# Moving the output transposes on TensorE and the weight magnitudes on ScalarE inside the eight attention blocks

## The chip, the cores and the metric

The kernel runs on all 8 cores of one Trainium2 chip. Every core gets one of the 8 sequences (4096 tokens of 1024 features) and all the weights, and computes it alone: nothing is exchanged. The metric is the device time in microseconds of the slowest core, the median of several executions. The engines are TensorE (PE in the profile, its weight loads PEld), VectorE (DVE), ScalarE (ACT), GpSimd (POOL) and the DMA queues, of which SyncE (SP) issues most.

## The reference, cut

```python
xn = layernorm(x)                                  # (8, 4096, 1024)
# mixer: chunks of 64 tokens, real FFT along the chunk: 33 frequencies
Xh = rfft(chunks);  X_low, X_high = Xh[:, :, :4], Xh[:, :, 4:]
A_r = block_causal_attention(X_low.real, qw, kw, vw, ow)   # 256 rows, 16 heads, 4 kv heads
A_i = block_causal_attention(X_low.imag, ...)
#   scores = q k / 8, masked by chunk; p = softmax(scores); o = p v; o @ ow.T
H   = causal_conv(X_high) -> gelu -> pointwise;  A_high = H * gate + X_high
Y   = irfft(concat(alpha * A_low + (1 - alpha) * X_low, A_high))
# FFN with block floating point: every 32 values share one exponent, 3 mantissa bits
h   = gelu(quant(xn) @ quant(w_fc).T + b_fc)
g   = silu(quant(h) @ quant(w_proj).T + b_proj)
out = x + Y * g
```

The two FFN weights are quantised inside the kernel: 32 units of 128x2048 values, for each of which the largest magnitude of every block of 32 is found, the exponent is taken from it, and the values are rounded.

## The kernel before

The instruction streams of the five engines are written out by hand and run in that order; semaphores join them. Four stages follow each other on a core: the FFT as matmuls, the convolution and the pointwise matmuls, which last until about 340 us; the attention, to about 440 us; its output projection and the first FFN tiles, whose start depends on the last weight units; and the rest of the FFN to the end.

The attention has 8 blocks, b = 0 to 7: four with the real and four with the imaginary rows, each of 4 heads. For one block:

- `pe_scores(b)` on TensorE: 16 matmuls into the four banks of `psA`, in four groups `hb`; before each group it waits until ScalarE has read that bank for the block before (`s_exp`).
- `dve_max(b)` on VectorE: row maxima (`mx`, L1357 and L1358), then the negative bias `nb` (L1360).
- `act_exp(b)` on ScalarE: eight exponentials from `psA` to `Pex` (L1536, L1538).
- `pe_ptr(b)`: 12 transposes of `Pex` into `psB` (L746); `act_pt(b)`: ScalarE copies them to `PT` (L1547).
- `pe_pv(b)`: 12 matmuls of `PT` with the values into `psB` (L765 to L769).
- `dve_norm(b)`: VectorE takes the reciprocals `rc` (L1369) and writes the normalised output `Ob` (L1372).
- `pe_otr(b)`: four small transposes of `Ob` (L778); `act_ot(b)`: ScalarE copies them into the projection's operand, which lies in `qwA_sb` (L1557).

`pe_pv(b)` also waits for `act_ot(b-1)`, and `act_exp(b+1)` for `dve_max(b+1)`.

Into the same streams the quantisation of the weight units is woven. `n` is a unit's number in the order of work. SyncE loads its 1 MB into one of two halves of `wst` (`load_wu`, L558), as soon as VectorE has read unit n-2 out of it (`v_wfree`). `act_wab(n)` on ScalarE, called the magnitudes below, waits for that load (`wst_ld`) and writes absolute values in bf16 (L1593) into `wab` for even n and into `g32` for odd n (`g` in the profile). `dve_w` then works in three parts: part 0 the maxima over them (L1068, L1070), part 1 the scales and the rounding out of `wst` into `wq` (L1083), after which the half of `wst` is free, and part 2 the multiplication back (L1101). In block b, for b from 1 to 6, VectorE executes `dve_max(b+1)`, `dve_norm(b)`, part 2 of unit 18+b, and parts 0 and 1 of unit 19+b. The same queue of SyncE also stores the finished units and, every second block, loads 2 MB of finished weights into `WfcT` (L443). In blocks 1 and 3 ScalarE also executes `act_xn`, a normalisation of 128x1024 values (L1634).

After block 7 VectorE goes on with units 25 to 28. The FFN's second row of tiles starts on TensorE once `xqT_t` has been transposed by DMA, which waits for part 1 of unit 30.

Of the kernel before, what the change touches and what calls it, by code (L numbers as in the profile page):

```python
# [80 lines left out]
def build_program():  # L81
# [245 lines left out]
    def bankA(k, w=512):  # L327
        return psA.ap()[:, 512 * k:512 * k + w]
# [44 lines left out]
    def wstage(n):  # L373
        return wst.ap()[:, 2048 * (n % 2):2048 * (n % 2) + 2048]
# [7 lines left out]
    def wabs(n):  # L382
        if n >= NSP:
            return wqs(n)
        return g32.ap().bitcast(BF16) if n % 2 else wab.ap()
# [332 lines left out]
    def pe_scores(e, b):  # L718
        comp, tp = b // 4, b % 4
        if b == 0:  # L720
            e.wait_ge(s_q, 8)
            e.wait_ge(v_k, 2)
        for hb in range(4):
            if b >= 1:
                e.wait_ge(s_exp, 4 * b - 3 + hb)
            i = 2 * tp + hb // 2
            r = slice(64 * (hb % 2), 64 * (hb % 2) + 64)
            bk = bankA(hb)
            qa = 512 * i + 256 * comp
            ka = 512 * (i // 4) + 256 * comp  # L730
            e.matmul(bk[:, 0:128], QT.ap()[r, qa:qa + 128], KT.ap()[r, ka:ka + 128],
                     start=True, stop=False)
            e.matmul(bk[:, 0:128], I128b.ap(), maskb.ap(), start=False, stop=True)
            e.matmul(bk[:, 128:384], QT.ap()[r, qa + 128:qa + 256], KT.ap()[r, ka:ka + 256],
                     start=True, stop=False)
            last = e.matmul(bk[:, 256:384], I128b.ap(), maskb.ap(), start=False, stop=True)
        last.then_inc(t_sc, 1)

    def pe_ptr(e, b):
        e.wait_ge(s_exp, 4 * b + 4)  # L740
        if b == 0:
            e.wait_ge(v_k, 2)
        else:
            e.wait_ge(s_pt, b)
        for z in range(12):
            last = e.transpose(psB.ap().bitcast(BF16)[:, 128 * z:128 * z + 128],  # L746
                               Pex.ap()[:, 1536 * (b % 2) + 128 * z:
                                        1536 * (b % 2) + 128 * z + 128], I128b.ap())
        last.then_inc(t_tr, 1)
# [23 lines left out]
    def pe_otr(e, b):  # L773
        e.wait_ge(v_ob, b + 1)
        for qh in range(2):
            for i2 in range(2):
                c = 2 * (512 * (2 + qh) + 384) + 128 * i2
                last = e.transpose(psB.ap().bitcast(BF16)[:, c:c + 128],  # L778
                                   Ob.ap()[:, 256 * qh + 128 * i2:256 * qh + 128 * i2 + 128],
                                   I128b.ap())  # L780
        last.then_inc(t_ot, 1)
# [97 lines left out]
    def tensor_program(e):  # L879
        e.wait_ge(fp_ld, 16)  # L880
        for n in range(8):
            pe_dft(e, n)
        e.wait_ge(cst_ld, 16 * NCST)
        for g in range(4):
            for z in range(16):
                pe_conv(e, g, z)
                if z == 8 and g >= 1:
                    pe_gate(e, g)
                if z == (9 if g else 12):
                    pe_wtr(e, 4 * g)  # L890
            for q in range(4):
                k = 4 * g + q
                n = 8 * g + 8 + 2 * q
                if g == 0 and q == 0:
                    pe_gate(e, 0)
                    pe_pw(e, k, 0)
                    pe_gbc(e, k)
                else:
                    pe_gbc(e, k)
                    pe_pw(e, k, 0)  # L900
                if g < 3:
                    pe_dft(e, n)
                if q == 3 and g < 3:
                    pe_wtr(e, 4 * g + 3)
                    pe_dft(e, n + 1)
                pe_pw(e, k, 1)
                if q < 3 and g < 3:
                    pe_dft(e, n + 1)
                if q < (2 if g < 3 else 3):
                    if q == 0:  # L910
                        e.wait_ge(s_conv, 16 * g + 16)
                    pe_wtr(e, 4 * g + 1 + q)

        pe_qkv(e)
        pe_scores(e, 0)
        for b in range(8):
            if b + 1 < 8:
                pe_scores(e, b + 1)
            pe_ptr(e, b)
            pe_pv(e, b)  # L920
            pe_otr(e, b)
        pe_oproj(e)
        pe_ffn(e)

# [182 lines left out]
    def xs_q(n):  # L1107
        return xe.ap()[:, 1024 * n:1024 * n + 1024] if n < 4 else xa_t.ap()
# [434 lines left out]
    def act_pt(e, b):  # L1543
        e.wait_ge(t_tr, b + 1)
        if b >= 1:
            e.wait_ge(t_pv, b)
        e.copy(PT.ap(), psB.ap().bitcast(BF16)[:, 0:1536]).then_inc(s_pt, 1)  # L1547
# [37 lines left out]
    def act_wab(e, n):  # L1585
        e.wait_ge(wst_ld[n % 2], 16 * (n // 2 + 1))
        if n >= NSP:
            e.wait_ge(v_xfree, n - NSP + 1)
        elif n >= 18:
            e.wait_ge(v_wab, n - 17)  # L1590
        if n == 17:
            e.wait_ge(v_ghl, 4)
        e.activation(wabs(n), wstage(n), AF.Abs, scale=ABS_SC).then_inc(s_wab, 1)  # L1593
# [35 lines left out]
    def act_xn(e, n):  # L1629
        if n < 4:  # L1630
            e.wait_ge(xe_ld[n // 2], 32)
        else:
            e.wait_ge(xa_ld, 16 * (n - 3))
        e.activation(xs_q(n), xs_q(n), AF.Identity, bias=nmr_t.ap()[:, n:n + 1],  # L1634
                     scale=rstd_t.ap()[:, n:n + 1]).then_inc(s_xn, 1)
# [39 lines left out]
    def scalar_program(e):  # L1675
        act_xnb(e, 0)
        for n in range(8):
            if n + 1 < 8:
                act_xnb(e, n + 1)
            act_ev(e, n)  # L1680
            if n == 0:
                e.wait_ge(cst_ld, 16 * NCST)
                e.activation(alpha_th.ap(), alpha_t.ap(), AF.Tanh, scale=0.5).then_inc(s_al, 1)
            if n >= 4:
                for j in range(KS):
                    c = n + 8 * (j + KS)
                    last = e.activation(dwdg_ap(1, j, n), I128b.ap(), AF.Copy,
                                        scale=dw_t.ap()[:, c:c + 1])
                last.then_inc(s_dw, 1)
        for g in range(4):  # L1690
            for z in range(16):
                act_conv(e, g, z)
                if z == 6 and g < 3:
                    act_xnb(e, 8 * g + 8)
                    act_xnb(e, 8 * g + 9)
                if z == 9 and g >= 1:
                    act_gate(e, g)
                if z == (10 if g else 13):
                    act_wev(e, 4 * g)
            if g == 0:  # L1700
                act_gate(e, 0)
            for q in range(4):
                k = 4 * g + q
                n = 8 * g + 8 + 2 * q
                act_gbc(e, k)
                if g < 3:
                    act_ev(e, n)
                    if q < 3:
                        act_xnb(e, n + 2)
                if q == 3 and g < 3:  # L1710
                    act_wev(e, 4 * g + 3)
                if q == 2 and g == 3:
                    act_wab(e, 16)
                if g < 3:
                    act_ev(e, n + 1)
                    if q < 3:
                        act_xnb(e, n + 3)
                if q < (2 if g < 3 else 3):
                    act_wev(e, 4 * g + 1 + q)
        act_wab(e, 17)  # L1720
        for i in range(8):
            e.wait_ge(t_q, i + 1)
            e.copy(QT.ap()[:, 512 * i:512 * i + 512], bankA(i % 4)).then_inc(s_q, 1)
            if i == 1:
                act_wab(e, 18)
        act_wab(e, 19)
        act_xn(e, 0)
        act_xn(e, 1)
        act_exp(e, 0)
        for b in range(8):  # L1730
            act_pt(e, b)
            if b + 1 < 8:
                act_exp(e, b + 1)
            act_ot(e, b)
            act_wab(e, 20 + b)
            if b in (1, 3):
                act_xn(e, 2 + b // 2)
        e.wait_ge(v_al, 1)
        for mt in range(4):
            if mt == 2:  # L1740
                act_wab(e, 28)
            e.wait_ge(t_op, mt + 1)
            e.activation(Lo.ap()[:, D * mt:D * mt + D],
                         psA.ap()[:, 1024 * (mt % 2):1024 * (mt % 2) + 1024], AF.Copy,
                         scale=alpha_sg.ap()[:, 0:1]).then_inc(s_lo, 1)
        act_wab(e, 29)
        act_ffn(e)
# [76 lines left out]
```

## Time and profile before

| what | value |
|---|---|
| time before, median of 3 runs (lowest to highest) | 1382.71 us (1377.85 to 1383.37) |
| time of the profiled execution | 1385.32 us |
| span of the profiled core (4, the slowest) | 1383.7 us |
| spans of the eight cores | 1371.9 to 1383.7 us |
| PE busy, share of the span | 1252.6 us (91%) |
| DVE busy | 1019.7 us (74%) |
| ACT busy | 658.8 us (48%) |
| POOL busy | 58.1 us (4%) |
| DMA share and GB/s in slices 11 to 14 of 40 (380 to 519 us) | 0.7, 0.7, 0.9, 0.3; 267, 260, 296, 105 |

The page divides the span into 40 slices of 34.6 us. TensorE is busy in nine tenths or more of nearly every slice from 494 us on, and in 5 to 7 tenths of the slices of the attention, where its granted clock is 0.5 of full speed. Times below are microseconds from the start of the span of core 4 unless another core is named.

### The profile page before, as it was taken

What the parts mean: (1) busy time and instruction counts of PE and PEld (TensorE: products, weight loads), DVE (VectorE), ACT (ScalarE), POOL (GpSimd) and SP (SyncE); (2) the same over time, 40 slices, a digit from 0 to 9 for tenths busy, and PEclk for the clock granted to TensorE, in tenths of its full rate; (3) what the DMA queues carried; (4) which work ended last, traced back from release to release, by engine and by line L of the source; (5) the groups of instructions that cost most, each with busy time, mean ns of one, the idle gap of its engine ahead of it and who ended that gap; (6) DMA issues with size and microseconds to landing.
All of it is one profiled execution on the core that took longest, in us unless ns stands there. A gap on an engine that the chain in (4) does not pass through costs nothing.

```text
span 1383.7 us, 24278 instructions; the slowest of 8 cores (1371.9 to 1383.7 us)
## 1 busy us (share of the span) xinstructions
PE 1252.6 (91%) x8336; PEld 812.2 (59%) x8336; DVE 1019.7 (74%) x1422; ACT 658.8 (48%) x1245; POOL 58.1 (4%) x99
## 2 busy tenths in 40 slices
PE   2768989899656979999999999999999999999997
PEld 1335555555333764856757667576585775866753
DVE  6567878767887778687776876867768777687657
ACT  5645656533664662725527345264362542725511
POOL 1501120100000000000000000000000000000000
PEclk9989999999556989999999999999999999999999
DMA  8975585588477932123222231231313322222131
GB/s 200 208 189 197 170 220 193 132 194 240 167 267 260 296 105 77 62 62 100 62 85 77 54 106 55 77 97 44 105 58 66 99 61 86 72 57 94 52 87 61
DMA packets 82006, 169.37 MB, mean 122 GB/s; under 512 B 40285, under 2 KB 42398, under 8 KB 77790
## 3 DMA queue, kind: packets, MB, share of 16 engines
q1 hardware_dynamic: 66542, 127.72, 29.4%
q0 software_dynamic: 11312, 25.43, 9.1%
q10 hardware_dynamic: 4032, 14.68, 3.3%
q8 instruction: 68, 1.11, 0.3%
q14 instruction: 52, 0.43, 0.1%
HBM read 130.85 MB, written 40.11 MB: 124 GB/s over the span
## 4 chain that ended last, share of the span: by engine, by line
PE 73%; DVE 7%; DMA 5%; DVEq 5%; ACT 5%; issue 3%; another core or an unknown queue 1%; ACTq 0%; POOL 0%; SPq 0%; POOLq 0%
PE psB L976 30%; PE psA L958 29%; PE psA L824 5%; DMA wst<-wpjP 3%; PE psB L854 3%; PE psA L854 2%; DVEq L1316 1%; PE psB L713 1%; DMA xt<-x 1%; PE psA L987 1%; DVE Hg L1386 1%; PE psB L875 1%; DVEq L1146 1%; DMA hg_s<-Hg 1%; ACT xnb_t L1510 1%
## 5 line engine op out<-in xcount | busy, mean ns | idle before, releaser
L958 PE MATMUL psA<-xqT_t,WfcT 128*128 128x256 bf16 x3840 | 428.5, 273 | 7.5 <-DMA xqT_t<-hq_t 7.5
L976 PE MATMUL psB<-WpjT,hq_t 128*128 128x512 bf16 x1920 | 417.0, 379 | 3.2 <-DVE WpjT L1101 3.2
L958 PEld LDWEIGHTS psA<-xqT_t,WfcT 128*128 128x128 bf16 x3840 | 376.8, 98 | 61.4 <-issue 7.8
L1613 ACT ACTIVATE h_t<-psA,bfc_t 128x256 f32<-128x256 f32 x512 | 215.0, 474 | 332.3 <-PE psA L958 331.0
L976 PEld LDWEIGHTS psB<-WpjT,hq_t 128*128 128x128 bf16 x1920 | 187.8, 98 | 226.8 <-issue 3.5
L1147 DVE TENSOR_TENSOR acc_t<-acc_t,ab_t 128x512 bf16<-128x512 bf16 x224 | 95.3, 426 | 133.0 <-ACT ab_t L1626 123.5
L1174 DVE TENSOR_TENSOR hq_t<-h_t,rsb_t 128x2048 int16<-128x2048 f32 x64 | 146.5, 2289 | 51.2 <-PE psB L976 49.1
L1626 ACT ACTIVATE ab_t<-h_t 128x512 bf16<-128x512 f32 x256 | 160.4, 633 | 13.9 <-DVE acc_t L1147 13.8
L1634 ACT ACTIVATE xa_t<-xa_t,nmr_t,rstd_t 128x1024 f32<-128x1024 f32 x28 | 34.6, 1237 | 106.1 <-DMA xa_t<-x 106.1
L1178 DVE TENSOR_TENSOR hq_t<-hq_t,scb_t 128x2048 bf16<-128x2048 int16 x64 | 78.4, 1225 | 6.3 <-issue 0.4
L854 PE MATMUL psB<-pwi_sb,Hbi 128*116 128x512 bf16 x256 | 60.2, 390 | 7.6 <-DMA pwi_sb<-pwiT 7.6
L854 PE MATMUL psA<-pwr_sb,Hbr 128*116 128x512 bf16 x256 | 57.9, 379 | 1.5 <-DVE Hg L1386 1.5
L670 PE MATMUL psB<-Fp_sb,xnb_t 128*128 128x128 bf16 x256 | 23.1, 243 | 38.0 <-ACT xnb_t L1510 31.4
L1101 DVE TENSOR_TENSOR wq<-wq,wsc 128x2048 bf16<-128x2048 int16 x28 | 51.4, 1835 | 2.9
L854 PEld LDWEIGHTS psB<-pwi_sb,Hbi 128*116 128x116 bf16 x256 | 33.9, 136 | 28.6 <-issue 10.1
L824 PE MATMUL psA<-cp_r,dwdg 128*128 128x464 bf16 (+6 forms) x224 | 44.5, 362 | 3.7 <-ACT XlTb L1528 3.7
L854 PEld LDWEIGHTS psA<-pwr_sb,Hbr 128*116 128x116 bf16 x256 | 33.4, 132 | 23.7 <-issue 3.6
L824 PE MATMUL psA<-cp_i,dwdg 128*128 128x448 bf16 (+6 forms) x224 | 42.4, 343 | 4.1 <-ACT Hbr L1572 2.4
L1062 DVE TENSOR_REDUCE wam<-wst 128x64 f32<-128x2048 f32 x16 | 36.5, 2282 | 12.0 <-DMA wst<-wfcP 12.0
L670 PEld LDWEIGHTS psB<-Fp_sb,xnb_t 128*128 128x128 bf16 x256 | 18.6, 109 | 45.4 <-issue 42.6
L1098 DVE TENSOR_TENSOR wq<-wst,wrs 128x2048 int16<-128x2048 f32 x16 | 36.7, 2293 | 8.2 <-DMA wfc_s<-wq 6.0
L1510 ACT ACTIVATE xnb_t<-xt,nmr_t,rstd_t 128x1024 bf16<-128x1024 f32 x32 | 40.2, 1257 | 4.9 <-DVE nmr_t L1304 3.2
(184 smaller groups left out, 1338.1 us busy)
## 6 DMA issues: line engine op xcount, KB each, us to landing
wst<-wfcP SPq DMA_DIRECT2D x16, 1024.0 KB, 8.2
wst<-wpjP SPq DMA_DIRECT2D x16, 1024.0 KB, 8.7
x_t<-x SPq DMA_DIRECT2D x30, 512.0 KB, 3.5
out<-x_t SPq DMA_DIRECT2D x30, 512.0 KB, 2.6
xt<-x ACTq DMA_DIRECT2D x28, 512.0 KB, 6.7
xa_t<-x SPq DMA_DIRECT2D x28, 512.0 KB, 3.6
wfc_s<-wq SPq DMA_DIRECT2D x16, 512.0 KB, 4.4
WfcT<-wfc_s SPq DMA_DIRECT2D x4, 2048.0 KB, 10.3
```

Of the source, the lines that this page charges most:

```text
L670: last = e.matmul(sl[:, 128 * dblk:128 * dblk + 128], half(xnb_t, n)[:, 128 * dblk:128 * dblk + 128], Fp.ap(), start=True, stop=True)
L824: last = e.matmul(dst[:, :, s:L], dwdg_ap(comp, KS - 1 - s, dblk), src[:, :, 0:L - s], start=(s == 0), stop=(s == KS - 1))
L854: last = e.matmul(ps[:, 512 * hf:512 * hf + 512], hb.ap()[:, c0:c0 + 116], pw.ap()[:, D * d + 512 * hf:D * d + 512 * hf + 512], start=(d = ...
L958: last = e.matmul(psA.ap()[:, 512 * (q % 4) + TT * r: 512 * (q % 4) + TT * r + TT], WfcT.ap()[:, 1024 * t + 128 * s:1024 * t + 128 * s + 128],
L976: last = e.matmul(bankB(2 * a + nh), hq_t.ap()[:, TT * t + 128 * a:TT * t + 128 * a + 128], wp4[:, 8 * nh:8 * nh + 8, t, :], start=(t == 0 ...
L1101: e.tensor_tensor(dst, dsti, scb, op=AluOpType.mult).then_inc(v_wq, 1)
L1147: e.tensor_tensor(acc_t.ap(), abp(m - 1) if q == 1 else acc_t.ap(), abp(m), op=AluOpType.max).then_inc(v_ab, 1)
L1174: e.tensor_tensor(tok3(hi, TT), tok3(h_t.ap()[:, sl], TT), rsb_t.ap().unsqueeze(1).broadcast_to([128, 8, TT]), op=AluOpType.mult).then_inc ...
L1178: e.tensor_tensor(tok3(hq_t.ap()[:, sl], TT), tok3(hi, TT), scb_t.ap().unsqueeze(1).broadcast_to([128, 8, TT]), op=AluOpType.mult).then_in ...
L1510: e.activation(half(xnb_t, n), quarter(xt, n), AF.Identity, bias=nmr_t.ap()[:, n:n + 1], scale=rstd_t.ap()[:, n:n + 1]).then_inc(s_xnb, 1)
L1613: last = e.activation(h_t.ap()[:, TT * t:TT * t + TT], psA.ap()[:, 512 * (q % 4) + TT * r: 512 * (q % 4) + TT * r + TT], AF.Gelu, bias=bfc ...
L1626: e.activation(abp(m), h_t.ap()[:, 512 * q:512 * q + 512], AF.Abs, scale=ABS_SC).then_inc(s_ab, 1)
```

## The change

On TensorE the four small transposes of block b-1 now stand behind the scores of block b+1 and in front of the transposes of `Pex` of block b; those of block 7 stand behind the loop. On ScalarE the magnitudes of unit 19+b now stand behind the copy of `PT` in block b, for b from 1 to 7, where before those of unit 20+b stood behind the copy of the output; those of unit 27 stand behind the loop. VectorE, GpSimd and SyncE have the same instructions in the same order, and no wait or buffer is changed.

```diff
         for b in range(8):
             if b + 1 < 8:
                 pe_scores(e, b + 1)
+            if b >= 1:
+                pe_otr(e, b - 1)
             pe_ptr(e, b)
             pe_pv(e, b)
-            pe_otr(e, b)
+        pe_otr(e, 7)
         pe_oproj(e)
...
         for b in range(8):
             act_pt(e, b)
+            if b >= 1:
+                act_wab(e, 19 + b)
             if b + 1 < 8:
                 act_exp(e, b + 1)
             act_ot(e, b)
-            act_wab(e, 20 + b)
             if b in (1, 3):
                 act_xn(e, 2 + b // 2)
+        act_wab(e, 27)
```

TensorE, from the last product with the values of block 0 to the transposes of block 1, before. A row is one instruction with its source line, what it writes and reads, its shape and the semaphores it waits for; the four groups of the scores read alike, and one is shown.

```order
L769 MATMUL psB<-V,PT 128x65
L778 MATMUL psB<-I128b_sb,Ob 128x128 [waits s_v_ob]
L778 MATMUL psB<-I128b_sb,Ob 128x128 x3
L731 MATMUL psA<-KT,QT 128x128 [waits s_s_exp]
L733 MATMUL psA<-maskb,I128b_sb 128x128
L734 MATMUL psA<-KT,QT 128x256
L736 MATMUL psA<-maskb,I128b_sb 128x128
...
L746 MATMUL psB<-I128b_sb,Pex 128x128 [waits s_s_exp,s_s_pt]
```

The same place now:

```order
L769 MATMUL psB<-V,PT 128x65
L731 MATMUL psA<-KT,QT 128x128 [waits s_s_exp]
L733 MATMUL psA<-maskb,I128b_sb 128x128
L734 MATMUL psA<-KT,QT 128x256
L736 MATMUL psA<-maskb,I128b_sb 128x128
...
L778 MATMUL psB<-I128b_sb,Ob 128x128 [waits s_v_ob]
L778 MATMUL psB<-I128b_sb,Ob 128x128 x3
L746 MATMUL psB<-I128b_sb,Pex 128x128 [waits s_s_exp,s_s_pt]
```

The wait for `s_v_ob`, VectorE's normalised output, stood in front of the scores and stands behind them.

ScalarE, from the exponentials of block 3 to those of block 4, before. `wab<-wst` is unit 22.

```order
L1536 ACTIVATE Pex<-psA,nb 128x128 [waits s_v_max,s_t_tr]
...
L1557 COPY qwA_sb<-psB 128x2x4x32 [waits s_t_ot]
L1557 COPY qwA_sb<-psB 128x2x4x32
L1593 ACTIVATE wab<-wst 128x2048 [waits s_wst_ld0,s_v_wab]
L1547 COPY PT<-psB 128x1536 [waits s_t_tr,s_t_pv]
L1536 ACTIVATE Pex<-psA,nb 128x128 [waits s_v_max,s_t_tr]
```

The same place now; lines from here on have moved by two.

```order
L1538 ACTIVATE Pex<-psA,nb 128x128 [waits s_v_max,s_t_tr]
...
L1559 COPY qwA_sb<-psB 128x2x4x32 [waits s_t_ot]
L1559 COPY qwA_sb<-psB 128x2x4x32
L1549 COPY PT<-psB 128x1536 [waits s_t_tr,s_t_pv]
L1595 ACTIVATE wab<-wst 128x2048 [waits s_wst_ld0,s_v_wab]
L1538 ACTIVATE Pex<-psA,nb 128x128 [waits s_v_max,s_t_tr]
```

The magnitudes, with their wait for the load, have gone from in front of the copy of `PT` to between that copy and the next exponentials.

## Rows read from the trace of the kernel before

**Rows 1.** Spans and mean granted clock of two cores.

```profile
core 1: 1382.6 us, clock 0.956
core 4: 1383.7 us, clock 0.958
```

**Rows 2.** Windows, core 4: bounds, length, busy us (count) per engine, PEclk, DMA share, GB/s.

```profile
560.00:1383.70 823.70, 815.36 (x5531) 540.88 (x5528) 600.20 (x724) 360.19 (x729) 0.00 (x0) 1.00 0.25 75
```

**Rows 3.** Chain that ended last, 330 to 520 us: start, us, what.

```profile
380.86 8.90 DMA wst<-wpjP
...
443.61 9.08 DMA wst<-wpjP
...
488.37 5.88 DMA xqT_t<-hq_t
```

**Rows 4.** Timeline of ACT: start, us, engine, line, operation, tiles, [idle before, releaser].

```profile
389.89 1.91 ACT L1593 ACTIVATE wab<-wst 128x2048 bf16<-128x2048 f32 x1 [3.85 <-DMA wst<-wpjP]
391.71 1.42 ACT L1547 COPY PT<-psB 128x1536 bf16<-128x1536 bf16 x1
393.03 0.37 ACT L1536 ACTIVATE Pex<-psA,nb 128x128 bf16<-128x128 f32 x1
...
396.29 0.65 ACT L1557 COPY qwA_sb<-psB 128x256 bf16<-128x256 bf16 x2 [0.65 <-PE psB L778]
...
399.14 1.22 ACT L1634 ACTIVATE xe<-xe,nmr_t,rstd_t 128x1024 f32<-128x1024 f32 x1
```

**Rows 5.** Timeline of DVE: reciprocals of blocks 1, 2, 3 and 7, maxima between the first two.

```profile
373.20 0.25 DVE L1369 RECIPROCAL rc<-psB 128x4 f32<-128x4 f32 x2
...
380.69 0.68 DVE L1357 TENSOR_REDUCE mx<-psA 128x4 f32<-128x512 f32 x1
...
383.07 0.25 DVE L1369 RECIPROCAL rc<-psB 128x4 f32<-128x4 f32 x2 [0.32 <-PE psB L769]
...
394.38 0.25 DVE L1369 RECIPROCAL rc<-psB 128x4 f32<-128x4 f32 x2 [1.76 <-PE psB L769]
...
435.58 0.25 DVE L1369 RECIPROCAL rc<-psB 128x4 f32<-128x4 f32 x2 [2.73 <-PE psB L769]
```

**Rows 6.** Waits from 340 to 445 us, core 4: us in total, times, longest.

```profile
DVE rc L1369 <- PE psB L769: 8.0, 7, 2.7
```

**Rows 7.** The same view of core 6.

```profile
DVE rc L1369 <- PE psB L769: 4.3, 7, 1.4
```

**Rows 8.** Timeline of core 4, all engines, exponentials of block 0 to its `PT`.

```profile
353.23 0.37 ACT L1536 ACTIVATE Pex<-psA,nb 128x128 bf16<-128x128 f32 x1
...
354.11 0.26 PE L731 MATMUL psA<-KT,QT 64*128 64x128 bf16 x1 [4.43 <-ACT Pex L1538]
...
357.89 1.49 PE L746 MATMUL psB<-I128b_sb,Pex 128*128 128x128 bf16 x12
...
359.47 1.44 ACT L1547 COPY PT<-psB 128x1536 bf16<-128x1536 bf16 x1 [3.63 <-PE psB L746]
```

**Rows 9.** Timeline of PE: transposes of the output of block 3, then scores.

```profile
395.61 0.59 PE L778 MATMUL psB<-I128b_sb,Ob 128*128 128x128 bf16 x4 [1.41 <-DVE Ob L1372]
396.13 0.29 PE L731 MATMUL psA<-KT,QT 64*128 64x128 bf16 x1
```

**Rows 10.** Timeline of ACT: first exponential of block 7, magnitudes of unit 26.

```profile
425.11 0.37 ACT L1536 ACTIVATE Pex<-psA,nb 128x128 bf16<-128x128 f32 x1 [1.07 <-DVE nb L1360]
...
431.10 1.91 ACT L1593 ACTIVATE wab<-wst 128x2048 bf16<-128x2048 f32 x1 [2.85 <-DMA wst<-wpjP]
```

**Rows 11.** Timeline of PE: the transposes of `Pex` of block 7.

```profile
427.96 1.44 PE L746 MATMUL psB<-I128b_sb,Pex 128*128 128x128 bf16 x12 [0.86 <-ACT Pex L1538]
```

**Rows 12.** Windows, core 4: one block of the attention.

```profile
402.00:412.00 10.00, 6.62 (x44) 3.88 (x44) 8.75 (x18) 5.50 (x12) 0.00 (x0) 0.50 0.81 331
```

**Rows 13.** Timeline of PE: first and last matmul of the scores of block 0.

```profile
346.83 0.23 PE L731 MATMUL psA<-KT,QT 64*128 64x128 bf16 x1
...
349.45 0.23 PE L736 MATMUL psA<-maskb,I128b_sb 128*128 128x128 bf16 x1
```

## The prediction

> **What bounds the kernel now.** I read the windows by stage first. From 560 us on TensorE is busy 815.36 of 823.70 us at full clock [rows 2]: the FFN is bound by TensorE, the change doesn't touch it, and it keeps its length. What can move is its start. So next comes the chain that ended last, in the stretch before it [rows 3]. It does not run over TensorE's sums: it goes from loads of weight units (8.90 us, 9.08 us) over ScalarE's magnitudes and VectorE's rounding to the DMA that transposes the FFN's input, 488.37 + 5.88 = 494.25 us, on which TensorE waits. VectorE carries that chain from one unit to the next. Its order is fixed, so the question is how early it passes the normalisation of block 7, at 435.58 us [rows 5]; behind that point everything (units 25 to 30 and their loads) hangs on it by work that the change leaves alone.
>
> How fast do the blocks go before? From the normalisation of block 1 to that of block 2 it is 383.07 - 373.20 = 9.87 us, with 0.32 us of waiting for the product with the values; VectorE's own work in a block is thus 9.55 us [rows 5]. Six intervals at 9.55 would end at 430.5. The real ones end at 435.58, and in two kinds of place VectorE waits long: 1.76 us in block 3 and 2.73 us in block 7 (8.0 us over seven waits, with 1.2 us before block 0's that nothing here changes) [rows 5, 6]. ScalarE's timeline says why. In block 3 the magnitudes start at 389.89 after 3.85 us of waiting for their load, and only behind them, at 391.71, comes the copy of PT [rows 4]. In block 7 the same: magnitudes at 431.10 after a wait of 2.85 us, and the copy 1.8 us behind them [rows 10], although the transposes that it copies began at 427.96 [rows 11]. The load of a unit's weights delays an attention block that has no use for it.
>
> **The change, part by part.** Nothing is added or removed: 7 magnitudes of 1.82 us (391.71 - 389.89, start to start) and 8 times 4 transposes of 0.52 us (396.13 - 395.61) change place [rows 4, 9]. None of them issues a DMA, and SyncE and GpSimd are moved past by nothing.
>
> Transposes: before, TensorE ran product, normalisation by VectorE, small transposes, scores. That loop, copy of PT to copy of PT, is 2.67 us to the normalisation (394.38 - 391.71), 1.23 to the small transposes (395.61 - 394.38), 0.52, then 3.78 of scores and 1.58 to the copy (354.11 to 357.89 to 359.47) [rows 4, 5, 8, 9]: 9.78 us, which is what the undisturbed block shows to within 0.1. Now the scores wait only for the exponentials. The normalisation leaves the loop.
>
> Magnitudes: they enter it. The new loop is copy 1.32 us (393.03 - 391.71), magnitudes 1.82, first exponentials to scores 0.88 (354.11 - 353.23), scores 3.78, small transposes 0.52, transposes to copy 1.58 [rows 4, 8, 9]: 9.90 us. So 2.67 + 1.23 are replaced by 1.32 + 1.82 + 0.88, and an undisturbed block costs 0.03 to 0.12 us more, not less. VectorE's 9.55 stays below. The maxima are in time: VectorE reaches them 7.5 us after a normalisation (380.69 - 373.20) and needs 2.2 us (2.06 to the next reciprocals without the wait, and a little) [rows 5], so 2.67 + 9.7 = 12.4 us after the copy, against 9.90 + 3.14 = 13.0 when ScalarE wants them. In blocks 1 and 3 ScalarE also has the normalisation L1634: the copy of the output starts 0.68 us after the small transposes (396.29 - 395.61) and it and L1634 take about 0.5 + 1.2 us, 2.4 together, where the other way round TensorE is 0.52 + 1.58 = 2.1: 0.3 us each time [rows 4].
>
> The wait for the load: part 1 of unit 19+b ends 7.5 us after the normalisation of block b, that is 10.2 us after its copy, and with it the load of unit 21+b goes out. ScalarE now wants it in block b+2, 2 x 9.90 + 1.32 = 21.1 us after the copy. It may take 10.9 us; the load on the chain took 8.90 and a little [rows 3]. I take the wait as gone, with about 2 us to spare. VectorE wants the magnitudes 2.67 + 2.4 = 5.1 us after the copy and has them at 3.14. For unit 26 the space is smaller, since block 7 comes early, but there only VectorE's part 0 and the last copy of the output follow, about 3 us later.
>
> Sum for core 4. Block 1's normalisation stays at 373.20, where VectorE arrives without waiting. The exponentials of block 2 follow it as before, the scores come 0.7 us earlier, and the copy of block 2 comes at about 380.4, as before. Then copies at 390.3 (block 3), 400.5 (0.3 more for L1634), 410.4 and 420.3. In block 7 there are no further scores: magnitudes and copy of block 6 3.14, exponentials to transposes 2.85 (427.96 - 425.11), 1.58 to the copy [rows 8, 10, 11]: 427.9, and 2.67 later the normalisation, 430.6. VectorE alone would be there at 420.3 + 2.67 + 7.5 = 430.5; now both are late together. Against 435.58 that is 5.0 us. I take off 0.3, since the step from transposes to copy seldom shows its shortest value: **4.7 us**. Bounds: with each step 0.1 us longer (six steps, five blocks) 3 us are lost and 1.7 remain; without any loss against VectorE's own 9.55, 373.20 + 5 x 9.55 + 7.5 = 428.5, so 7.1 at most.
>
> Behind block 7 nothing hides the 4.7 us, and nothing adds to them: unit 26's part 1, the load on the chain at 443.61, its 9.08 us and all up to 494.25 follow the same work, so TensorE's FFN starts 4.7 us earlier. Other cores gain by what they wait: core 6, with 4.3 us of the wait against 8.0, perhaps 1 us [rows 6, 7]. The metric is the slowest core, and that is this one, with core 1 1.1 us behind [rows 1]. The profiled execution took 1385.32 us, 2.61 above the median; it becomes 1380.6, the median 1382.71 becomes 1378.0, a change of 0.34%. About 0.5% is what a measurement of this kernel can tell from no change.
>
> **A rule on the clock.** In the attention the granted clock is 0.50, the lower level of 1.2 GHz, although TensorE is busy 6.62 of 10 us [rows 12]; at the upper level, right behind the dense projections, the sixteen matmuls of the scores lay 2.62 us from first to last start [rows 13]. The Trainium skill, "TensorE: Matmul & The Clock Gate", Part 1 on the HAM clock gate, says that throttled is the default and sustained activity releases it. Before, scores, small transposes and transposes ran on behind each other too and the clock stayed, so the trace speaks against a rise; by the page one could come.
>
> **The rivals.**
> (1) The clock rises: the bursts now begin a little earlier and are the same size, so against it stands all of [rows 12]. Scores at the upper level save about 1.1 us a block (3.7 against 2.62 first to last start), the loop falls to about 8.8, and VectorE's 9.55 becomes the bound: 7.1 us, 1375.6. That is what the rule cited above would give.
> (2) The loop through ScalarE is longer than the sum of its steps, or a wait appears in it: at 10.4 us a block 2.5 of the 4.7 us go, 1380.5.
> (3) The gain is not passed on: behind block 7 the DMA engines are nearly full, and the load of unit 28 ends when the transfers in front of it let it. For it: 9.08 us on the chain, the longest of them. Against: those transfers are issued by the same chain and move with it. Half or more lost: 1381.
> (4) It doesn't do what it says: the wait for the load only changes its victim, since the exponentials now stand behind it. At landings of 8.9 us there is no wait left to move; at 11 to 12 us the gain is eaten: 1382.
> (5) Slower: the same mechanism beyond its point. In each even unit a landing beyond 10.9 us delays the exponentials one for one, and with them scores, transposes and VectorE. To be 7 us slower the 4.7 must be lost and 7 added, over units 22, 24 and 26 3.9 each: landings of 14.8 us, against 8.9. Time then 1390.
>
> **How the numbers follow.** Forecast 0.56; (1) 0.09; (2) 0.13; (3) 0.10; (4) 0.07; (5) 0.05. The range runs from rival (1) less the spread of the runs to a little above no change: 1373.5 to 1384.5; it leaves out (5) and the outer edges. Faster by over 0.5% (below 1375.8) is (1), and the part of the forecast whose measurement falls out high: 0.22. Slower by over 0.5% is (5) and a stray: 0.06. The rest, 0.72, lies within.
>
> **What would show it.** In the changed profile: no idle time of ScalarE in front of L1595 for a DMA in blocks 3, 5 and 7; copies of PT (L1549) 9.9 us apart, 7.6 from block 6 to 7; the reciprocals of block 7 near 430.6 if block 0 stands where it stood, 57.4 after those of block 1 (62.4 before); VectorE's waits there under 0.6 us; clock 0.50; the FFN's start the same distance (58.9 us) behind. Wrong would be the forecast if the blocks came over 10.2 us apart, if a DMA wait stood in front of L1595, or if the distance from block 7 to the FFN had grown.

## The result, and the profile after

| | before | changed |
|---|---|---|
| median of 16 runs | 1383.34 us | 1378.39 us |
| profiled execution | 1385.32 us | 1378.95 us |
| its span on the slowest core, core 4 both times | 1383.7 us | 1377.4 us |

The medians are of all 16 runs; the ratio leaves out four runs before and three of the changed kernel in which the cores of one half of the chip ran some per cent longer. It is 0.9973, with a 95% interval of 0.9963 to 0.9982: 3.7 us less, 2.5 to 5.1 by the interval. The forecast had been 0.9966. Of the 6.3 us between the two spans only a part is the change's: 5.4 us come from an earlier start of the attention and 5.1 from the attention itself, while 1.1 are lost behind block 7 and 3.1 in the FFN. VectorE's reciprocals on core 4 in the changed kernel (timeline; start, us, engine, line, operation, and in brackets the idle time before with its releaser):

```profile
367.79 0.25 DVE L1371 RECIPROCAL rc<-psB 128x4 f32<-128x4 f32 x2
377.69 0.25 DVE L1371 RECIPROCAL rc<-psB 128x4 f32<-128x4 f32 x2 [0.34 <-PE psB L769]
387.55 0.25 DVE L1371 RECIPROCAL rc<-psB 128x4 f32<-128x4 f32 x2 [0.31 <-PE psB L769]
397.74 0.25 DVE L1371 RECIPROCAL rc<-psB 128x4 f32<-128x4 f32 x2 [0.39 <-PE psB L769]
407.75 0.25 DVE L1371 RECIPROCAL rc<-psB 128x4 f32<-128x4 f32 x2 [0.46 <-PE psB L769]
...
425.05 0.25 DVE L1371 RECIPROCAL rc<-psB 128x4 f32<-128x4 f32 x2
```

Block 1's stand at 367.79, 5.4 us earlier than in [rows 5]. Nothing is changed ahead of them: where the attention begins differs by core and execution (block 0's on the eight cores: 353.8 to 362.2 us before, 350.8 to 356.8 after). From block 1 to block 7 it is 57.26 us, against 62.38, so the change gives core 4 5.1 us there. The blocks follow each other at 9.90, 9.86, 10.19, 10.01, 9.71 and 7.59 us, and the waits of 1.76 and 2.73 us are gone. What is left of the wait of [rows 6], in the view of waits from 340 to 445 us, is 2.9 us: 1.2 before block 0's reciprocals, which the change doesn't touch, and five of 0.2 to 0.5:

```profile
DVE rc L1371 <- PE psB L769: 2.9, 6, 1.2
```

ScalarE's timeline on core 4 in blocks 2, 3 and 6 shows the new place of the magnitudes (to be laid beside [rows 4] and [rows 10]):

```profile
384.86 1.44 ACT L1549 COPY PT<-psB 128x1536 bf16<-128x1536 bf16 x1 [0.69 <-PE psB L746]
386.19 1.91 ACT L1595 ACTIVATE wab<-wst 128x2048 bf16<-128x2048 f32 x1
388.00 0.36 ACT L1538 ACTIVATE Pex<-psA,nb 128x128 bf16<-128x128 f32 x1
...
393.38 0.65 ACT L1559 COPY qwA_sb<-psB 128x256 bf16<-128x256 bf16 x2 [2.78 <-PE psB L778]
393.92 1.25 ACT L1636 ACTIVATE xe<-xe,nmr_t,rstd_t 128x1024 f32<-128x1024 f32 x1
395.06 1.44 ACT L1549 COPY PT<-psB 128x1536 bf16<-128x1536 bf16 x1
...
423.70 1.91 ACT L1595 ACTIVATE wab<-wst 128x2048 bf16<-128x2048 f32 x1
...
433.47 1.91 ACT L1595 ACTIVATE g<-wst 128x2048 bf16<-128x2048 f32 x1 [5.87 <-DMA wst<-wpjP]
...
444.79 1.91 ACT L1595 ACTIVATE WpjT<-wst 128x2048 bf16<-128x2048 f32 x1 [5.46 <-DMA wst<-wpjP]
```

On core 4 no magnitudes in the loop wait for a load any more. The two that do, at 433.47 and 444.79, stand behind block 7, where no attention block hangs on them. On three other cores (1, 2 and 6) the magnitudes of unit 26, at the same place as those at 423.70, still wait 0.7, 0.9 and 1.8 us for their load. They stand behind the last copy of `PT`, so no block waits with them; on core 6 unit 28's load goes out 0.2 us later for it. L1636 still stands in front of a copy of `PT`. The chain that ended last on core 4 (330 to 500 us; start, us, what) has one long load left of the two of [rows 3], and it is longer than its forerunner:

```profile
433.07 11.59 DMA wst<-wpjP
...
480.29 4.53 DMA xqT_t<-hq_t
```

The FFN is TensorE's as before. The last 823.8 us in the windows of core 4 (bounds, length, busy us and count of PE, PEld, DVE, ACT, POOL, clock, DMA share, GB/s) are the same to 0.1 us as in [rows 2], and the clock of the attention is that of [rows 12]:

```profile
402.00:412.00 10.00, 6.66 (x46) 4.07 (x45) 8.65 (x17) 6.39 (x12) 0.00 (x0) 0.50 0.55 207
...
553.60:1377.40 823.80, 815.41 (x5531) 540.93 (x5529) 600.17 (x724) 360.26 (x729) 0.00 (x0) 1.00 0.25 75
```

Since single cores differ by several us for reasons of their own, the experiments are read by three distances in the profiled execution, each the mean of eight cores: **N1-7**, from the reciprocals of block 1 to those of block 7; **N7-F**, from there to the FFN's first matmul on `xqT_t`; **F-end**, from there to the end of the span. All are in us; ratios are to the kernel before, with their 95% intervals.

| kernel | N1-7 | N7-F | F-end | ratio |
|---|---|---|---|---|
| before | 60.94 | 57.91 | 889.84 | |
| changed | 57.25 | 58.10 | 890.82 | 0.9973 (0.9963 to 0.9982) |
| transposes alone | 62.91 | 58.07 | 890.02 | 1.0008 (0.9996 to 1.0019) |
| magnitudes alone | 57.06 | 58.37 | 890.01 | 0.9989 (0.9976 to 1.0001) |
| magnitudes alone, again | 57.01 | 58.21 | 889.86 | 0.9970 (0.9959 to 0.9980) |
| changed, again | 57.26 | 58.57 | 889.75 | 0.9974 (0.9961 to 0.9986) |
| transposes behind the product | 55.89 | 58.93 | 890.13 | 0.9969 (0.9956 to 0.9981) |
| last `WfcT` load late | 57.25 | 63.48 | 890.13 | 1.0010 (0.9999 to 1.0022) |
| `WpjT` loads late | 57.25 | 56.35 | 891.52 | 0.9963 (0.9946 to 0.9979) |
| all three edits | 55.90 | 52.92 | 891.28 | 0.9928 (0.9912 to 0.9944) |
| both queue edits on the kernel before | 61.17 | 52.39 | 890.49 | 0.9977 (0.9965 to 0.9990) |
| magnitudes alone and queue edits | 57.04 | 52.61 | 891.51 | 0.9946 (0.9928 to 0.9965) |
| magnitudes twice, before | 64.50 | 57.52 | 890.34 | |
| magnitudes twice, changed | 67.13 | 57.49 | 889.90 | |

The last two kernels are explained below; they ran once or twice, so they have no ratio. The attention of the changed kernel is 3.7 us shorter on the mean, as much as the ratio says for the whole. On core 6 N1-7 fell by 1.4 us (58.66 to 57.26), on core 5 by 5.8 (62.98 to 57.22): each core gained what it had waited, and all eight now lie within 0.07 us of each other.

### The profile page after: what moved, and what is told of

It reads as the page before. It is cut to its first block, busy times and chain, and to the rows that moved or that the text cites. A ratio compares the mean times of both kernels' runs of the same rounds, so it can differ in the third digit from the quotient of the medians.

```text
span 1377.4 us, 24278 instructions; the slowest of 8 cores (1365.2 to 1377.4 us)
## 1 busy us (share of the span) xinstructions
PE 1254.9 (91%) x8336; PEld 813.5 (59%) x8336; DVE 1019.9 (74%) x1422; ACT 658.1 (48%) x1245; POOL 58.1 (4%) x99
## 4 chain that ended last, share of the span: by engine, by line
PE 75%; DVE 6%; DMA 6%; DVEq 5%; ACT 3%; issue 3%; SPq 1%; POOL 0%; ACTq 0%; POOLq 0%
PE psB L978 30%; PE psA L960 29%; PE psA L824 4%; DMA pwi_sb<-pwiT 3%; PE psB L854 3%; PE psA L854 2%; DVEq L1318 1%; PE psA L686 1%; PE psA L989 1%; DVE Hg L1388 1%; PE psB L875 1%; DMA wst<-wpjP 1%; DVEq L1148 1%; PE psB L713 1%; DMA xt<-x 1%
## 5 line engine op out<-in xcount | busy, mean ns | idle before, releaser
L1636 ACT ACTIVATE xa_t<-xa_t,nmr_t,rstd_t 128x1024 f32<-128x1024 f32 x28 | 34.6, 1237 | 105.3 <-DMA xa_t<-x 105.3
L1064 DVE TENSOR_REDUCE wam<-wst 128x64 f32<-128x2048 f32 x16 | 36.5, 2283 | 10.4 <-DMA wst<-wfcP 10.4
```

## The experiments

### Which half of the change carries the gain

Transposes alone, against the kernel before:

```diff
+            if b >= 1:
+                pe_otr(e, b - 1)
             pe_ptr(e, b)
             pe_pv(e, b)
-            pe_otr(e, b)
+        pe_otr(e, 7)
```

> Only TensorE's order is changed: the small transposes of block b-1 behind the scores of block b+1. ScalarE's magnitudes of unit 20+b stay in front of the copy of PT of block b+1. Theory A (the gain comes from taking the load's wait out from in front of the copy): this part alone is worth nothing. The copy still waits for the loads of units 22, 24 and 26, each pair of blocks needs about 10.2 + 8.9 + 1.8 = 21 us, the normalisations of blocks 1 and 7 lie 61 to 62.5 us apart as before (62.4), ScalarE waits 3 to 4 us for a load in front of the copies of blocks 3, 5 and 7, ratio 1.000. Theory B (the gain comes from the normalisation leaving the path of the scores): they lie 57 to 58 us apart, ratio 0.997.

Measured: N1-7 is 62.91, 2.0 us longer than before, and the ratio 1.0008 (0.9996 to 1.0019) can't be told from no change. On core 0 the blocks came after 11.69, 9.55, 11.73, 9.56, 10.56 and 9.72 us. The two longest begin with blocks 1 and 3, and no load is what they wait for: ScalarE of core 0 in the first of them, then TensorE's transposes there.

```profile
375.31 0.65 ACT L1559 COPY qwA_sb<-psB 128x256 bf16<-128x256 bf16 x2 [2.78 <-PE psB L778]
375.84 1.92 ACT L1595 ACTIVATE g<-wst 128x2048 bf16<-128x2048 f32 x1
377.65 1.24 ACT L1636 ACTIVATE xe<-xe,nmr_t,rstd_t 128x1024 f32<-128x1024 f32 x1
378.78 1.44 ACT L1549 COPY PT<-psB 128x1536 bf16<-128x1536 bf16 x1
```

```profile
375.01 1.49 PE L746 MATMUL psB<-I128b_sb,Pex 128*128 128x128 bf16 x12
```

The transposes of `Pex` end at 376.5, but their copy starts at 378.78. The small transposes now come late, and ScalarE has the copy of the output, the magnitudes and the normalisation in a row behind them and in front of the copy of `PT`. Of the waits of 3 to 4 us for loads that I had expected in blocks 3, 5 and 7 those of blocks 3 and 5 didn't come: these blocks run so late that the loads are there. That of block 7 did, with 1.7 to 3.5 us on the eight cores. So the transposes alone leave one wait for a load in place and put new work in front of the copies.

Magnitudes alone, against the kernel before:

```diff
             act_pt(e, b)
+            if b >= 1:
+                act_wab(e, 19 + b)
             if b + 1 < 8:
                 act_exp(e, b + 1)
             act_ot(e, b)
-            act_wab(e, 20 + b)
             if b in (1, 3):
                 act_xn(e, 2 + b // 2)
+        act_wab(e, 27)
```

> Only ScalarE's order is changed: the magnitudes of unit 19+b behind the copy of PT of block b. TensorE keeps the small transposes in front of the scores. Theory A: this part alone brings all of it. The loop is the old one of 9.8 to 9.87 us over the normalisation, the one through the magnitudes is 9.4 without the small transposes in it, and the normalisation L1636 no longer delays a copy: blocks 1 and 7 57.0 us apart (57.3 with both parts), ratio 0.997. Theory B: the magnitudes in front of the exponentials cost their 1.8 us per block as soon as the scores still wait for the normalisation: 61 us or more, ratio 1.000 or above.

Measured: N1-7 is 57.06, as short as with both halves. The ratio, 0.9989, was higher than the distances let expect, so both kernels ran once more side by side:

> ScalarE's magnitudes moved alone, TensorE as before, again beside the changed kernel. Same expectation: the attention from block 1 to 7 in 57.0 to 57.1 us on all cores (changed kernel 57.25), the ratio within 0.001 of the changed kernel's if the trace tells the whole of it.

> The changed kernel again, on the same chip and in the same rounds as the magnitudes alone, since the two gave 0.9973 and 0.9989 in different sessions while their attention took the same time in the profile. If the trace tells the whole of it, both have the same ratio to before within 0.001, between 0.9970 and 0.9990. If moving the transposes is worth something that the profiled execution does not show, the changed kernel stays lower by 0.0015 or more.

Measured: 0.9970 (0.9959 to 0.9980) and 0.9974 (0.9961 to 0.9986), 1377.29 and 1377.33 us. Why the first time gave 0.9989 isn't known; its interval and that of the repeat still overlap. By the traces, which agree both times, and by the repeat the whole gain is the magnitudes'; the move of the transposes adds nothing to it that can be measured, and in the traces costs 0.2 us of N1-7.

### What is in the loop

To see whether ScalarE's magnitudes are now in the loop, five of them (units 21 to 25) are carried out twice, in both kernels. The second execution writes the same values again.

```diff
+        if 21 <= n < 26:
+            e.activation(wabs(n), wstage(n), AF.Abs, scale=ABS_SC)
+            e.drain()
```

> The kernel before, with the magnitudes of units 21 to 25 computed twice (about 1.9 us more each, the same values). Theory (before, the magnitudes lie beside the scores, and only where they wait for a load are they in the path): hidden for units 21, 23 and 25 but for some 0.3 us, in full for units 22 and 24, whose end releases the copy of PT. Blocks 1 to 7 in 64.5 to 65.5 us against 60.9 (mean of the cores), 4 us more.

> The changed kernel, with the magnitudes of units 21 to 25 computed twice. Theory (the loop is copy, magnitudes, exponentials, scores, small transposes, transposes: 9.90 us): each of the five is paid in full, blocks 1 to 7 in 66.5 to 67 us against 57.25. Rival (VectorE or the normalisation is still the bound): 5 x 0.5 us at most come through as slack is used up first, 60 us or less.

Measured: N1-7 grows by 9.9 us in the changed kernel (57.25 to 67.13, the same on every core) and by 3.6 us in the kernel before (60.94 to 64.50). Five second executions of 1.98 us each, from start to start in the timeline below, are 9.9 us: in the changed kernel the loop pays for all of it. Core 4 of the changed kernel with the double magnitudes, ScalarE:

```profile
387.07 1.44 ACT L1549 COPY PT<-psB 128x1536 bf16<-128x1536 bf16 x1 [0.69 <-PE psB L746]
388.40 1.91 ACT L1596 ACTIVATE wab<-wst 128x2048 bf16<-128x2048 f32 x1
390.38 1.91 ACT L1598 ACTIVATE wab<-wst 128x2048 bf16<-128x2048 f32 x1
392.20 0.35 ACT L1538 ACTIVATE Pex<-psA,nb 128x128 bf16<-128x128 f32 x1
...
399.24 1.44 ACT L1549 COPY PT<-psB 128x1536 bf16<-128x1536 bf16 x1
```

and VectorE, which waits in each such block for what the loop brings late:

```profile
389.75 0.25 DVE L1371 RECIPROCAL rc<-psB 128x4 f32<-128x4 f32 x2 [1.99 <-PE psB L769]
401.92 0.25 DVE L1371 RECIPROCAL rc<-psB 128x4 f32<-128x4 f32 x2 [2.08 <-PE psB L769]
413.76 0.25 DVE L1371 RECIPROCAL rc<-psB 128x4 f32<-128x4 f32 x2 [2.00 <-PE psB L769]
```

The change has put the magnitudes themselves into the loop; what it won is the wait for their load.

The small transposes too stand in that loop, in front of those of `Pex`. This edit of the changed kernel puts them behind the product, and the copy of the output one block later, with the waits that this needs:

```diff
             if b + 1 < 8:
                 pe_scores(e, b + 1)
-            if b >= 1:
-                pe_otr(e, b - 1)
             pe_ptr(e, b)
             pe_pv(e, b)
+            if b >= 1:
+                pe_otr(e, b - 1)
...
-            act_ot(e, b)
+            if b >= 1:
+                act_ot(e, b - 1)
```

> The changed kernel, but the small transposes of block b-1 stand behind the product with the values of block b, and ScalarE copies them behind the exponentials of block b+1 (with the waits that this needs on the banks of psB). They leave the loop copy, magnitudes, exponentials, scores, transposes of Pex: 9.90 - 0.52 = 9.4 us. Theory A (that loop is the bound after the change): now VectorE's 9.55 is, blocks 1 and 7 lie 5 x 9.55 + 7.5 = 55.3 us apart instead of 57.3, ratio 0.9955. Rival 1 (the loop is bound by something else, or ScalarE's copy with its new wait holds the next copy of PT up): 57 us or more. Rival 2 (DMA takes it back): 55.3, but block 7 to the FFN grows from 60 to 62, ratio 0.997.

Measured: N1-7 is 55.89, 1.36 us less. VectorE of core 4:

```profile
372.31 0.25 DVE L1375 RECIPROCAL rc<-psB 128x4 f32<-128x4 f32 x2
381.90 0.25 DVE L1375 RECIPROCAL rc<-psB 128x4 f32<-128x4 f32 x2
391.44 0.25 DVE L1375 RECIPROCAL rc<-psB 128x4 f32<-128x4 f32 x2
401.25 0.25 DVE L1375 RECIPROCAL rc<-psB 128x4 f32<-128x4 f32 x2
```

There is no idle time before them, and the intervals are 9.59, 9.54 and 9.81: VectorE's own 9.55, taken from [rows 5] before the result, is the bound now. The 55.3 us of the expectation were missed by 0.6, since the interval behind block 3 is 0.25 longer and the last one, in which VectorE waits 0.2 us, is 7.8 and not 7.5. The ratio is 0.9969 (0.9956 to 0.9981), which can't be told from the changed kernel's: 1.36 us are a thousandth of the time, less than the interval is wide, and N7-F is 0.8 us longer than in the changed kernel (0.4 than in its repeat).

### What bounds the stretch behind block 7

On core 4 of the changed kernel unit 28's load takes 11.59 us. SyncE issues it while two others are on their way, unit 27's and the last 2 MB into `WfcT`:

```profile
425.10 0.33 SPq L558 DMA_DIRECT2D wst<-wpjP  x1
...
428.14 0.37 SPq L443 DMA_DIRECT2D WfcT<-wfc_s  x1
...
433.07 0.33 SPq L558 DMA_DIRECT2D wst<-wpjP  x1
```

From block 7's reciprocals (425.05) it is 3.1 us to the `WfcT` load and 8.0 to unit 28's, on core 4 of the kernel before too (438.68 and 443.61 behind 435.58). Unit 27's load is released in block 6, and block 7 now follows that block sooner. So it goes out 0.05 us behind block 7's reciprocals, where before it went out 2.65 us ahead of them:

```profile
432.93 0.33 SPq L558 DMA_DIRECT2D wst<-wpjP  x1
```

The first try was to take that `WfcT` load out of the way, behind the loop that issues the unit loads. (It then stands behind the load of unit 29 and the store of unit 27 as well, further back than the expectation says. `load_wf` is the same load as a function.)

```diff
-            e.dma_start(out=WfcT.ap()[:, 8192 * b:8192 * b + 8192].rearrange(
-                "p (u x) -> p u x", u=4), in_=wfc_s[4 * b:4 * b + 4].rearrange(
-                "u p x -> p u x")).then_inc(wf_ld[b], 16)
+            if b < 3:
+                load_wf(e, b)
             for n in (20 + 2 * b, 21 + 2 * b):
                 load_wu(e, n + 2)
                 store_wu(e, n)
+        load_wf(e, 3)
```

> The changed kernel, with the last of the four 2 MB loads of WfcT issued behind the load of unit 28 and the store of unit 26 instead of in front of the load of unit 28. Theory A (the 1.1 us between block 7 and the FFN were lost because the load of unit 28 shares the DMA engines with that load, which block 7's earlier end pushed into the load of unit 27): the load of unit 28 lands in 7 to 9 us instead of 11.6, block 7 to the FFN falls from 60.0 to 57.5 us, ratio to before 0.996. Rival (the whole stretch is bound by the bytes that must move, whatever their order): unit 28 lands earlier but unit 30, 31 or the DMA transposes later, distance still 59 to 60, ratio 0.997.

Measured: N7-F is 63.48, 5.4 us longer, and the time 1.0010 (0.9999 to 1.0022), which eats the change's gain. The load did get short: on core 0 6.21 us, where the changed kernel has 11.06. But the chain of core 0 ends in this:

```profile
434.45 6.21 DMA wst<-wpjP
...
476.07 13.35 DMA xqT_t<-hq_t
```

and the window of that transfer has the DMA engines full (share 1.08) and TensorE idle:

```profile
476.00:490.00 14.00, 0.34 (x2) 0.29 (x3) 8.41 (x14) 3.88 (x9) 0.00 (x0) 0.56 1.08 317
```

The 2 MB themselves are not what it meets: SyncE issues them at 442.57, they take 14.1 us, and the transposing DMA is issued at 474.46. But right behind them SyncE issues the four stores `lo_s<-Lo`, whose median from issue to landing grows from 5.4 to 13.1 us, and GpSimd waits for these stores before it issues three loads of 2 MB into `WpjT`. Core 0 of the changed kernel, then of this one:

```profile
451.89 2.23 POOL L657 DMA_DIRECT2D WpjT<-wpj_s  x3 [131.16 <-DMA lo_s<-Lo]
```

```profile
460.04 2.23 POOL L662 DMA_DIRECT2D WpjT<-wpj_s  x3 [137.79 <-DMA lo_s<-Lo]
```

The 6 MB start 8 us later and take 21.7 us (median of the three), into the time of the transposing DMA. On the mean that DMA is issued 4.3 us sooner behind block 7 (48.26 us against 52.58), as the short load of unit 28 promised, and then takes 15.2 us to the FFN where it took 5.5. So the second try, on the changed kernel, holds two of those three loads back until `xqT_t` is there:

```diff
         for b in range(3):
+            if b == 1:
+                e.wait_ge(xt_tr[0], 16 * 2)
+                e.wait_ge(xt_tr[1], 16 * 2)
             e.dma_start(out=WpjT.ap()[:, 8192 * b:8192 * b + 8192].rearrange(
```

> The changed kernel, but the second and third of the three 2 MB loads of WpjT on GpSimd's queue wait for the DMA transposes of xqT_t. Theory (behind block 7 the DMA engines are the bound and the transposes share them with the loads of WpjT): the transposes' landing falls from about 4.5 to 5.3 us to about 3, block 7 to the FFN from 58.1 (mean of the cores) to 56 or 56.5, ratio 0.9955 to 0.996. The loads, 4 MB, then take some 12 to 15 us from the FFN's start and are needed 33 us behind it, so they cost nothing there. Rival: VectorE and ScalarE set the stretch, DMA has slack: no change, 0.997.

Measured: from the issue of the transposing DMA to the FFN 4.40 us on every core, where the changed kernel has 5.5 on the mean and 6.17 on core 4. N7-F is 56.35, 1.75 us less, and the time 0.9963 (0.9946 to 0.9979).

With both tails together, and the transposes behind the product as well:

> Three edits together on the changed kernel: the small transposes behind the product with the values, the last load of WfcT behind the loads of units 28 and 29, and the second and third load of WpjT behind the DMA transposes of xqT_t. The second alone lost 5.4 us because the transposes then took 13 us instead of 5 on full DMA engines; with the third they should find the engines free. Expected: blocks 1 to 7 in 55.9 us, unit 28's load in 6 to 7 us, transposes in 3 to 5 us, block 7 to the FFN 52.5 to 54 us (58.1), ratio 0.992 to 0.993. Rival (the bytes of the stretch must move before the transposes whatever waits): 57 us or more and no better than 0.9965.

Measured: 1371.82 us, 0.9928 (0.9912 to 0.9944), the best of all kernels here. N1-7 is 55.90 and N7-F 52.92, 5.2 us less than in the changed kernel. On core 0 unit 28's load was issued at 429.69 and its magnitudes began at 436.29; the transposing DMA is short, and TensorE takes it up 4.4 us behind its issue (SyncE, ScalarE and TensorE of core 0):

```profile
429.69 0.33 SPq L563 DMA_DIRECT2D wst<-wpjP  x1
...
469.93 2.62 SPq L518 DMA_TRANSPOSE xqT_t<-hq_t  x2
```

```profile
436.29 1.90 ACT L1609 ACTIVATE WpjT<-wst 128x2048 bf16<-128x2048 f32 x1
```

```profile
474.31 5.90 PE L972 MATMUL psA<-xqT_t,WfcT 128*128 128x256 bf16 x41 [3.38 <-ACT h_t L1629]
```

Two kernels take the parts of this one apart. The two queue edits on the kernel before:

> The kernel before, attention unchanged, with only the two edits on the queues: the last load of WfcT behind the loads of units 28 and 29, and the second and third load of WpjT behind the DMA transposes of xqT_t. If these are independent of the change: blocks 1 to 7 in 60.9 us as before, block 7 to the FFN 53 us instead of 57.9, ratio 0.9965. If block 7 has to be early for them to pay: 56 us or more, ratio 0.999.

Measured: N7-F 52.39, N1-7 61.17 and 0.9977 (0.9965 to 0.9990). The tail's 5.5 us need nothing of the attention's change. And the magnitudes alone with the queue edits:

> The magnitudes moved alone, TensorE as before, with the two edits on the queues. Blocks 1 to 7 in 57.0 us, block 7 to the FFN 53 us: 1.1 us above the three edits together, ratio 0.9935 to 0.994.

Measured: N1-7 57.04, N7-F 52.61 and 0.9946 (0.9928 to 0.9965). The two gains add: 0.9970 (magnitudes alone, again) times 0.9977 is 0.9947. Against it the transposes behind the product bring the best kernel another 1.1 us of N1-7. In the times that isn't shown, since the intervals of 0.9946 and 0.9928 overlap.

## Why the prediction was right, and where it was not

**The wait for the load** was the gain, as predicted. It is gone in front of the copies of blocks 3, 5 and 7, and the magnitudes alone give all of the gain while the transposes alone give none. That the wait would only change its victim (rival 4) is excluded by the row at 386.19: behind the copy, no idle time, exponentials at 388.00. That landings grow beyond their slack (rivals 4 and 5) would show there too. The prediction had seen that unit 26's slack in block 7 is smaller, and on three cores of eight it wasn't enough, by 0.7 to 1.8 us; on core 4 it was.

**The sum of the attention** held to 0.14 us: 57.4 was predicted for core 4 from block 1 to 7 and 57.26 measured. Its terms held as well: 7.6 us from block 6 to 7 (7.59), 0.3 for the normalisation in block 3 (10.19 against 9.86 to 9.90), VectorE's waits behind block 0's under 0.6 us (the longest on core 4 is 0.46). What the normalisation cost in block 1 can't be read from the 9.90 us there, since VectorE and not the loop fixed when block 1's reciprocals came. The loop's new member was shown by doubling it, +9.9 us against +3.6, and rival 2, 10.4 us a block, is excluded by the intervals. Core 6 gained 1.4 us, where "perhaps 1" stood.

**The clock** stayed at 0.50 in the attention, from 378 to 408 us on all eight cores, so rival 1 didn't come. The row of [rows 12] and its counterpart after have TensorE busy 6.62 and 6.66 of 10 us. The Trainium skill, "TensorE: Matmul & The Clock Gate", Part 1 on the HAM clock gate, has sustained activity release the throttle. In this attention nothing released it, before or after.

**The step that missed** is the last one, "behind block 7 nothing hides the 4.7 us, and nothing adds to them". The distance to the FFN was to stay at 58.9 us on core 4 and was 60.01, 1.1 us longer. Unit 28's load took 11.59 where [rows 3] have 9.08 (+2.5), and the transposing DMA took 1.35 us less (7.52 us from issue to FFN before, 6.17 after). I had argued against rival 3 that the transfers in front are issued by the same chain and move with it. One of them doesn't: unit 27's load is released in block 6, and by the shorter way from block 6 to 7 it came 2.7 us nearer to unit 28's. That the transfers in front set the length of unit 28's load was shown by taking one away: with the late `WfcT` load it fell from 11.06 to 6.21 us on core 0. How much the change loses to this is less certain, since on single cores N7-F changed by -2.3 to +2.4 us and on the mean by +0.2 (+0.7 in the repeat). The table gives a trend: from 67.13 us of attention to 55.89 N7-F grows from 57.49 to 58.93, 0.13 us for each us won. With the queue edits it is 52.39 to 52.92 for 5.3 us, 0.10. So, as an estimate from these means, about a tenth of a gain in the attention is given back behind it: less than half a microsecond here, and not the half of the gain that rival 3 had feared.

**The total** came out at 3.7 us by the ratio, against 4.7, which still lies in its interval of 2.5 to 5.1 us; the repeat of the changed kernel gave 3.6. As far as it missed, the step is "the metric is the slowest core, and that is this one". Core 4 had waited most but one in the profiled execution; the slowest core of a run is decided as well by where its attention begins (8.4 us between the first and the last core before, 6.0 after) and by the FFN's first projection (below). The ratio is nearer to the mean of the cores' gains, 3.7 us, than to core 4's 5.1. That 4.7 came so near is in part luck: core 4's attention gained 0.4 more, and its way to the FFN gave 1.1 back.

**The transposes' move**, half of the change, I had costed as a part of a sum (2.67 + 1.23 replaced) without asking whether one half alone would do. The magnitudes alone have 57.06 and 57.01 us where both halves have 57.25 and 57.26: the old loop of 9.78 us and the new one of 9.90 are so near each other that the move is worth nothing here.

## What to carry to other kernels

When a wait for a load stands in a loop that doesn't use the load, moving it to where the load has landed can be worth more than shortening the loop: here the magnitudes went into the loop, lengthened an undisturbed block by about 0.1 us and still shortened the six blocks by 3.7 us. After such a change, cost each half alone, and look for the next bound beforehand, which VectorE's own 9.55 us a block gave to 0.1 us a block. Where the DMA engines are full in front of a transfer that TensorE needs, postpone what nobody needs yet, and check who waits for what is queued behind it: one move alone lost 5.4 us, because other loads then started later, and with two of those held back as well it was a part of the 5.2 us won.

## What the runs showed of the hardware

**The FFN's first projection has three durations.** It is 128 matmuls for the same tile, in these two kernels with the same idle time of 3.2 us ahead of them on every core. Three cores of the changed kernel, 5, 0 and 4:

```profile
513.22 27.79 PE L978 MATMUL psB<-WpjT,hq_t 128*128 128x512 bf16 x128 [3.21 <-DVE WpjT L1103]
```

```profile
515.15 29.47 PE L978 MATMUL psB<-WpjT,hq_t 128*128 128x512 bf16 x128 [3.22 <-DVE WpjT L1103]
```

```profile
519.01 30.54 PE L978 MATMUL psB<-WpjT,hq_t 128*128 128x512 bf16 x128 [3.21 <-DVE WpjT L1103]
```

and the windows of the first 6 us of each, in the same order, where the clock is the third number from the end:

```profile
513.20:519.20 6.00, 5.98 (x28) 2.76 (x29) 4.58 (x10) 1.76 (x2) 0.00 (x0) 1.00 0.37 146
```

```profile
515.10:521.10 6.00, 5.95 (x20) 2.42 (x21) 4.58 (x10) 1.76 (x2) 0.00 (x0) 0.72 0.32 128
```

```profile
519.00:525.00 6.00, 5.99 (x16) 2.12 (x17) 4.58 (x10) 1.76 (x2) 0.00 (x0) 0.53 0.34 135
```

Behind the same gap the granted clock is the upper level of 2.4 GHz, the lower of 1.2 GHz for a part of the 6 us, or the lower for nearly all of them. The kernel before had 27.79 or 29.47 on its cores, the changed one 30.54 to 30.68 on three, core 4 among them, which cost it 2.7 us of its gain; in its repeat the mean is 28.6 against 29.3. It can't be told as an effect of the change. The four kernels with two `WpjT` loads held back had 29.4 to 30.1 on the mean, 0.6 to 1.2 us more than before's 28.84, which is a part of why 5.5 us less of N7-F gave only about 3.2 us of time (1.4 to 4.8 by the interval). Only 1 of their 32 cores had 27.79, against 42 of the 80 cores of the other ten profiled executions, so this is hardly chance. On 20 of the 32 the idle time ahead is also longer, 3.35 to 4.98 us; on the other 12 it is 3.2 us as everywhere. How the held loads come to lengthen the projection stays open. Against 27.79 the two longer durations cost a core 1.7 and 2.8 us; closing the gap in front of the projection wasn't tried.

**A transposing DMA took 4.4 to 15.2 us, by what else was on its way.** From its issue to its reader the same one took 4.4 us with two of the three `WpjT` loads held back, 5.5 us on the mean when all three had been issued 25 us before it, and 15.2 us when they had been issued 14.5 us before it and the DMA engines were full.
